# A graph network kernel: degrees inverted in the first phase instead of the second, and TensorE's node-block steps moved one chunk later into the middle of a chunk

**Profiler page.** One profiled execution on the slowest core, in us unless ns is written; L12 is line 12 of the kernel. 1 busy time (PEld: TensorE's weight loads), 2 busy tenths in 40 slices (PEclk: granted clock), 3 DMA queues, 4 the chain that ended last, 5 costly groups with the idle time before them and its releaser, 6 DMA issues. The chain is left out here.

```text
span 2534.5 us, 46227 instructions
## 1 busy us (share of the span) xinstructions
PE 2093.7 (83%) x14169; PEld 1297.0 (51%) x14169; DVE 1694.6 (67%) x5470; ACT 636.4 (25%) x1117; POOL 1667.3 (66%) x1624
## 2 busy tenths in 40 slices
PE   8798999898999998984877788887787787786576
PEld 5465566565665665652444444444444444443436
DVE  5576577576575675665778778678787687677212
ACT  2233233333332333321222222122222122121111
POOL 1777777777777777735777777767767777763000
PEclk9999999999899999996988898888899899888756
DMA  2333333233232333312333333333333333221804
GB/s 59 89 85 81 79 87 86 77 90 80 77 87 76 90 83 81 85 54 77 94 94 94 85 92 98 86 90 93 86 95 94 87 96 97 70 69 29 339 25 169
DMA packets 217679, 228.59 MB, mean 90 GB/s; under 512 B 127597, under 2 KB 138990, under 8 KB 216002
## 3 DMA queue, kind: packets, MB, share of 16 engines
q1 hardware_dynamic: 162226, 170.94, 20.3%
q0 software_dynamic: 51584, 52.93, 11.4%
q10 hardware_dynamic: 3616, 1.69, 0.3%
HBM read 172.98 MB, written 52.41 MB: 89 GB/s over the span
## 5 line engine op out<-in xcount | busy, mean ns | idle before, releaser
L598 POOL DMA_INDIRECT arena<-send_tab,idx_ring x812 | 833.0, 1026 | 377.8 <-issue 265.5
L598 POOL DMA_INDIRECT more_slots<-send_tab,idx_ring x800 | 821.3, 1027 | 262.8 <-issue 258.5
L1546 DVE TENSOR_REDUCE var_buf<-arena 128x8 f32<-128x520 f32 x303 | 209.6, 693 | 361.1 <-ACT arena L785 360.8
L780 ACT ACTIVATE arena<-ps_pre,packed 128x512 f32<-128x512 f32 x303 | 208.3, 687 | 889.3 <-PE ps_pre L1058 622.3
L1521 DVE TENSOR_SCALAR arena<-arena,now_key 128x950 bf16<-128x950 f16 x808 | 384.1, 482 | 5.7 <-PE ps_zt L997 2.7
L1079 PEld LDWEIGHTS ps_seg<-arena 128*64 128x64 f32 x4848 | 291.4, 146 | 186.4 <-issue 180.6
L1016 PE MATMUL ps_y<-w_bd,arena 128*128 128x128 f32 x2424 | 377.8, 303 | 0.0
L1016 PEld LDWEIGHTS ps_y<-w_bd,arena 128*128 128x128 f32 x2424 | 317.2, 204 | 75.6 <-issue 75.6
L1079 PE MATMUL ps_seg<-arena 128*64 128x64 f32 x4848 | 334.2, 236 | 0.2 <-DVE agg L1575 0.2
L785 ACT ACTIVATE arena<-ps_y 128x512 f32<-128x512 f32 x303 | 181.0, 597 | 497.0 <-PE ps_y L1016 495.2
L1058 PE MATMUL ps_pre<-arena,packed 128*128 128x512 f32 x404 | 266.2, 745 | 3.0 <-ACT arena L791 3.0
(11 more groups left out here) (210 smaller groups left out, 2312.7 us busy)
## 6 DMA issues: line engine op xcount, KB each, us to landing
arena<-rel_dram SPq DMA_DIRECT2D x202, 228.0 KB
arena<-pairs_dram SPq DMA_DIRECT2D x9, 3087.5 KB, 15.1
e_dram<-arena SPq DMA_DIRECT2D x101, 256.0 KB
arena<-e_dram SPq DMA_DIRECT2D x101, 256.0 KB
pairs_dram<-arena SPq DMA_DIRECT2D x88, 237.5 KB
arena<-send_tab,idx_ring POOLq DMA_INDIRECT x812
more_slots<-send_tab,idx_ring POOLq DMA_INDIRECT x800
prw_ring<-recv_parts SPq DMA_DIRECT2D x404, 14.2 KB
```

The costliest lines, as they stand in the source:

```text
L598: nc.gpsimd.indirect_dma_start(out=g_deep[c % SLOTS][:, t, :], out_offset=None, in_=tab, in_offset=bass.IndirectOffsetOnAxis(ap=idx_ring[u ...
L780: nc.scalar.activation(h_buf[i], ps_pre[i][:, :], ACT.Silu, bias=bias).then_inc(h, 1)
L1546: v.tensor_reduce(out=var_buf[:, i * TILES:(i + 1) * TILES], in_=sq_buf[i][:, :, :], axis=AX.X, op=ALU.add).then_inc(done, 1)
```

**Old kernel.**

| | before |
|---|---|
| time, median of 3 | 2539.1 us (2537.76 to 2541.25) |
| the profiled execution | 2536.66 us, span 2534.5 us, mean granted clock 0.895 |
| TensorE busy | 2093.7 us (83%) |
| VectorE busy | 1694.6 us (67%) |
| GpSimd busy | 1667.3 us (66%) |
| ScalarE busy | 636.4 us (25%) |
| inversion, maximum (L1593) | 100 x 128x32, 18.1 us |
| inversion, reciprocal (L1595) | 100 x 128x32, 35.3 us |

**Reference program.**

```python
n = _ln(_mlp(node_feat, ...)); e = _ln(_mlp(edge_feat, ...))
for s in range(2):
    ce = concatenate([e, n[senders], n[receivers]], axis=-1)
    e = e + _ln(_mlp(ce, edge_blk...))
    agg = segment_sum(e, receivers, num_segments=N)
    n = n + _ln(_mlp(concatenate([n, agg]), node_blk...))
y = _mlp(n, dec...)
x = _layernorm(x + y)
# SAGE, twice:
msg_sum = segment_sum(x[src], dst, N)
deg = segment_sum(ones, dst, N)
h = msg_sum / maximum(deg, 1.0)[:, None] @ W_l + b + x @ W_r
# out = _layernorm(x + sage(relu(sage(x))))
```

**Modification.** The inversion takes 64 columns at a time. Those of the first six blocks are inverted in the first phase, from eight chunks after the block's last chunk, and those of the last block at chunks 8 and on of the second phase; TensorE's `node_step` calls for chunk c - 1 are made in the body of chunk c, in the first phase between the transposes (`back`) and `enc_pre`, in the second between `second` and `count_pairs`. The other engines' steps stay where they were.

```diff
--- before.py
+++ after.py
@@ -49,10 +49,10 @@
 SETS = 3
 GROUPS = [range(0, NCH % SPAN)] + [range(c, c + SPAN) for c in range(NCH % SPAN, NCH, SPAN)]
 HOME = len(GROUPS) - 1
-RDEG = 32
+RDEG = 64
 
 assert sum(TILES_OF) == NT and HALF == TILES * D and HI0 * WIN <= 512 and WROWS <= P
-assert SPAN * WIN <= 512 and NT * D_NODE <= 512 and RDEG * (NCH - 1) >= NT * P
+assert SPAN * WIN <= 512 and NT * D_NODE <= 512
 
 
 
@@ -358,6 +358,13 @@
                 j = c - READY[b] - 2
                 if 0 <= j < STEPS[p]:
                     yield b, j
+
+        def to_invert(p, c):
+
+            for b in range(NB):
+                i = c - (READY[b] + 8 if b < NB - 1 else 8)
+                if p == (b == NB - 1) and 0 <= i < TILES_OF[b] * P // RDEG:
+                    yield b, FIRST_TILE[b] * P + i * RDEG
 
         END = NCH + 1
         LAST = [READY[-1] + 2 + n for n in STEPS]
@@ -1107,6 +1114,7 @@
 
                 def body(c, k, u):
                     first, enc, nxt, now, old = (chunk(c, k, u, d) for d in (3, 2, 1, 0, -1))
+                    steps = [] if g else list(at_step(p, c - 1))
                     if p == 0:
                         if enc:
                             second(0, s["enc_h"], s["enc_z"], s["enc_y"], enc[0])
@@ -1117,6 +1125,8 @@
                             back(0, s["enc_z"], s["enc_e"], s["enc_zt"], nxt[0], z_enc[nxt[2]])
                         if old:
                             back(1, s["blk_z"], s["blk_e1"], s["blk_zt"], old[0], z_blk[old[2]])
+                        for b, j in steps:
+                            node_step(0, 0, b, j)
                         if first:
                             enc_pre(*first)
                         if old:
@@ -1132,12 +1142,11 @@
                             seg(*summing)
                         if p == 1 and nxt:
                             second(1, s["blk_h"], s["blk_z"], s["blk_y"], nxt[0])
+                        for b, j in steps:
+                            node_step(1, 0, b, j)
                         if p == 1 and now and not g:
                             for half in range(2):
                                 count_pairs(half, *now)
-                    if not g:
-                        for b, j in at_step(p, c):
-                            node_step(p, 0, b, j)
 
                 if g:
                     rounds(pe, *((1, 3), (1, 1), (0, 0), (0, 0))[p], body)
@@ -1145,7 +1154,7 @@
                         for j in range(STEPS[p]):
                             node_step(p, 1, b, j)
                 else:
-                    every((3, 1)[p], body, LAST[p])
+                    every((3, 1)[p], body, LAST[p] + 1)
 
             def weigh(p):
 
@@ -1588,10 +1597,11 @@
                         v.tensor_tensor(tgt, tgt, src, ALU.add).then_inc(s["added"], 1)
                         dve.wait_ge(s["added"], c * NSW + w + 1)
 
-                def invert(c):
-                    cols = rdeg[:, c * RDEG:(c + 1) * RDEG]
+                def invert(b, lo):
+                    cols = rdeg[:, lo:lo + RDEG]
+                    dve.wait_ge(nb["deg"], b + 1)
                     v.tensor_scalar(cols, cols, 1.0, None, ALU.max).then_inc(nb["inverted"], 1)
-                    dve.wait_ge(nb["inverted"], c + 1)
+                    dve.wait_ge(nb["inverted"], lo // RDEG + 1)
                     v.reciprocal(cols, cols)
 
                 def normal(lo, hi, fill, at):
@@ -1637,6 +1647,9 @@
                         add_up(old[0])
                     for b, j in steps:
                         node_step(0, b, j)
+                    if not g:
+                        for b, lo in to_invert(0, c):
+                            invert(b, lo)
 
                 def body_b(c, k, u):
                     new, nxt, now, old = (chunk(c, k, u, d) for d in (2, 1, 0, -1))
@@ -1663,8 +1676,9 @@
                             sums_one_hot(*nxt)
                     for b, j in steps:
                         normal_step(1, b, j)
-                    if now and not g and c < NCH - 1:
-                        invert(c)
+                    if not g:
+                        for b, lo in to_invert(1, c):
+                            invert(b, lo)
                     for b, j in steps:
                         node_step(1, b, j)
 
```

**Estimate beforehand.** TensorE was taken to bound the first phase, with GpSimd's gathers a close second limit in the second; 30 + 38 = 68 us off 2539 us gives about 2471 us, 8 in 10 between 2435 and 2500 us.

**Effect.** Change in run time: -3.3%.

| | before | changed |
|---|---|---|
| time, median of the runs beside each other | 2540.18 us | 2455.33 us (2454.36 to 2458.29) |
| ratio, 95% interval | | 0.9666 (0.965 to 0.9683) |
| span of the profiled execution | 2534.5 us | 2452.3 us |
| TensorE busy | 2093.7 us | 2068.7 us |
| GpSimd busy | 1667.3 us | 1649.2 us |

The kernel is 3.3% faster, 85 us. In the changed kernel the lines of TensorE's `node_step` and of the gathers stand 7 lower (L961 is L968, L1039 is L1046, L598 is L605), and those of VectorE's loop 9 lower (L1512 is L1521, L1575 is L1584).

The account below looks back on a forecast made before the run.

Parts of the forecast that it names:

- The gathers as the floor: Second phase: once step waits go, gathers bind; 0.042 us less each is 34 us, the rest returning as waits at L1039.
- the second phase, 38 us predicted: Second phase: 97.5 us of longest step waits go, gathers then bind; 34 us from gathers plus a little from lighter VectorE.
- First phase: 30 us predicted: First phase: TensorE is the limit; of 34.1 us of step waits 30 us recovered, nothing charged for about 50 inversions.
- the lighter VectorE of the second phase: Second phase: VectorE sheds 100 inversion pairs (53.4 us busy), which shortens the way to the next activation a little.
- The way to the other side: Mid-chunk steps still lacking input hold up the chunk's chain, inversions delay the first phase: about 2549 us; slower 0.03.

**Why the prediction was right, and where its sizes were off.**

The forecast was 2471 us, 68 us less than before, from 30 us in the first phase and 38 us in the second; measured were 2455.3 us, 85 us less, inside the forecast range of 2435 to 2500 us.

**Main cause.** A node block's MLP runs as a series of steps, one a chunk. Before, TensorE took each step at the end of the very chunk at whose end ScalarE and VectorE make its input, and stood still for it: 44.5 us in the first phase and 125.3 us in the second. One chunk later the input lies ready. With this alone the kernel took 2475.7 us beside 2542.2 us, so it gives 66.5 us. That lateness is the cause, and not the place in the middle of a chunk, is shown by the kernel that took the steps one chunk later at the end of the chunk: 2448.65 us beside the same 2542.2 us, with the inversions moved as in the change. Moving the inversions alone gave 16.7 us. The sum, 83.2 us, is the 85 us of the whole within its uncertainty.

**The gathers as the floor: right, its last digit by luck.** The prediction said that in the second phase GpSimd's gathers of sender rows would bind at 1.364 us each, the rate of a 90 us stretch with no block under way, and that the rest of the freed waits would come back as gather waits. The changed kernel issues 733 gathers in 1000 us of the second phase, 1.364 us each, and TensorE's gather waits of that phase rose from 119.8 to 187.6 us. The agreement to the last digit is luck: another 90 us stretch of the kernel before with no step of a block (1680 to 1770 us) had 64 gathers and not 66, 1.406 us each, and variants of the changed kernel had 1.359 us (steps at the end of the chunk) and 1.350 us (no inversions). With a quarter of the gathers left out the changed kernel fell to 2215.7 us and the kernel before to 2426.0 us: with the floor out of the way the change would be worth 210 us.

**The term that was mis-sized: the second phase, 38 us predicted, 63 us measured.** The prediction took 1.406 us a gather from a single 90 us stretch with a block under way and applied the 0.042 us difference to all the gathers, 34 us. Over the phase the old kernel needed 1050 us for 736 gathers, 1.427 us each, so the difference is 0.063 us, or about 50 us for 800. It also read the slower rate as one of the gathers. For the most part it was GpSimd standing still: 0.050 of the 0.063 us is idle time between gathers, 0.013 us their own length. In those 1050 us of its second phase (1250 to 2300 us) the kernel before has 17 pauses of over 0.5 us between gathers, up to 4.9 us, where 0.30 us is usual, 37 us more in all; each ends within 17 us of a step wait of TensorE. A gather may start only when TensorE has read the rows of the chunk four earlier, so by the code a TensorE that stands still for a step ends up stopping GpSimd. The changed kernel has a single pause of over 0.5 us in 1000 us, and so has the kernel with TensorE's steps alone moved; with the inversions alone moved there are 18. So around the steps the gathers were not the floor before, TensorE was.

Another 15 us came at the end: from the start of the memset behind the last gather to the last block's first product took 42.5 us before and 27.4 us after. Before, TensorE had 164 products left there and waited 14.4 us for inputs of the sixth block's steps; after, it had 112 left and waited 1.1 us for them. GpSimd's two memsets, and the product from which each interval ends:

```profile
2305.61 2.46 POOL L653 MEMSET agg<- 128x2816 f32 x1
...
2348.08 1.54 PE L946 MATMUL ps_node<-n_fm,packed 65*64 65x384 f32 x2 [0.70 <-DVE agg L1575]
```

```profile
2236.69 2.47 POOL L660 MEMSET agg<- 128x2816 f32 x1
...
2264.04 1.54 PE L953 MATMUL ps_node<-n_fm,packed 65*64 65x384 f32 x2 [1.17 <-DVE agg L1584]
```

**First phase: 30 us predicted, 21 us measured, and by another way.** The prediction took TensorE as the only limit there, so that its step waits would come back as time one for one. They did not: in place of 37.4 us of step waits stand 37.1 us more of gather waits (10.0 us before, 47.1 us after), because the gathers of that phase, 613 in 780 us or 1.272 us each, already ran close to the 1.25 us of one whose start nothing delays. Idle time fell by only 4.9 us. What fell is TensorE's busy time, 794.5 to 778.4 us for the same products, at a granted clock of 0.97 instead of 0.94. A few waits of up to 3.6 us had become many of at most 1.4 us; that this is why the clock rose is read from the traces, not isolated. With a quarter of the gathers left out the same change shortened that phase from 854.9 to 780.7 us, by about 35 us of idle time and 39 us of busy time (one timing each): without the gathers' limit 30 us would have been too little.

**Inversions: the gain was forecast too small, and the way is another.** The prediction gave the lighter VectorE of the second phase 4 us, by a shorter way to the next activation. With the inversions alone moved the kernel took 2525.5 us beside 2542.2 us, 0.4 to 0.9% less, 16.7 us by the medians. With inversions in the second phase a gather there takes 1.072 us (kernel before) and 1.076 us (TensorE's steps alone moved), and without most of them 1.052 us (inversions alone moved) and 1.059 us (the change). Where the gathers set the pace, as they do once the steps are moved, 0.016 us in each of 800 gathers is 13 us of the 20 us between 2475.7 and 2455.3 us. With the inversions alone moved, a gather came every 1.417 instead of 1.427 us, 8 us for 800 gathers; where the rest of the 16.7 us came from is open. An inversion does not lengthen a gather by itself: the 26 gathers of the kernel before that start under a reciprocal take 0.97 us in the mean. The 88 that start under VectorE's one-hot comparison take 1.52 us, with 0.70 us of it left in the mean; in the changed kernel 90 start under it and take 1.34 us, with 0.51 us left. So it is the place of the comparison against the gathers that moved, and not surely by the inversions' load: with none at all a gather takes 1.041 us, though that kernel has only six fewer in the phase than the change.

**The way to the other side** was that a step in the middle of a chunk might still find its input missing and hold up the chunk's own chain. In the changed kernel no step waits until the last block of a phase, but for 1.1 us of the sixth block. The 44 inversions of the first phase, 32.9 us of VectorE (8.6 and 24.3 us), did not delay it: with all inversions left out that phase ended no earlier (1140.7 against 1137.9 us).

**What to carry to other kernels.**

A step of side work on the bottleneck engine should be taken one iteration after its producers make its input; where in that iteration it stands made no difference here. Before summing the waits that such a shift removes, look for the next stream behind them and price the new time by the rate at which it runs undisturbed, but take the old rate over the whole phase and not from one stretch. Look also at the gaps between that stream's instructions: where they grow beyond their usual length, the stream itself is being held back, and the shift frees it. Work on an engine with slack can still move the time of the kernel if it shifts what runs against an instruction that the critical path needs.

**What the hardware showed beyond what I expected.**

A gather on GpSimd takes 0.94 us with 0.30 us to the next when undisturbed, but 1.96 us when it starts just behind the start of VectorE's one-hot comparison; the longest of the changed kernel's second phase took 2.91 us. VectorE, then GpSimd, in the changed kernel (start, duration):

```profile
1511.15 1.21 DVE L1521 TENSOR_TENSOR arena<-arena 128x1024 bf16<-128x1024 f32 x1
```

```profile
1509.97 0.95 POOL L605 DMA_INDIRECT more_slots<-send_tab,idx_ring  x1 [0.30 <-issue]
1511.22 1.96 POOL L605 DMA_INDIRECT more_slots<-send_tab,idx_ring  x1 [0.30 <-issue]
1513.48 0.94 POOL L605 DMA_INDIRECT more_slots<-send_tab,idx_ring  x1 [0.30 <-issue]
```

The gather that starts 0.07 us after the one-hot comparison takes 1.02 us longer than its neighbours, nearly the 1.14 us for which the comparison still runs. The kernel before shows the same with its L1512:

```profile
1263.05 1.22 DVE L1512 TENSOR_TENSOR arena<-arena 128x1024 bf16<-128x1024 f32 x1
```

```profile
1263.48 1.60 POOL L598 DMA_INDIRECT arena<-send_tab,idx_ring  x1 [0.31 <-issue]
```

Here 0.79 us of the comparison were left and the gather took 0.66 us more. The 31 gathers of the kernel before that start under VectorE's normalisation of `ps_y` (L1551), which has one of its two inputs in PSUM, take 0.94 us. This is overlap read from the traces, not an experiment. The Trainium skill, "SBUF — State Buffer", section "Who interferes with whom", says that VectorE and GpSimd share one pair of SBUF ports under an exclusive lock, and that an instruction of VectorE with two SBUF inputs contends with a GpSimd instruction that reads SBUF. The rows above agree: the comparison has two SBUF inputs, the gather reads its row numbers from `idx_ring` in SBUF, and it is longer by 1.02 and 0.66 us where 1.14 and 0.79 us of the comparison were left. Whether it is held at reading the row numbers or at writing its descriptors, these rows don't separate.

TensorE's clock follows waits of a few microseconds too. In the kernel before, after the 6.73 us wait for `x_em`, the same two products and the same 16 products take 2.08 and 1.97 us, and one chunk later, with no wait before them, 1.12 and 1.15 us:

```profile
1489.88 1.02 PE L984 MATMUL ps_node<-ident,x_em 128*16 128x128 f32 x4 [6.73 <-DVE x_em L1458]
...
1492.25 2.08 PE L1058 MATMUL ps_pre<-arena,packed 128*128 128x512 f32 x2
1494.26 1.97 PE L1079 MATMUL ps_seg<-arena 128*64 128x64 f32 x16
...
1501.60 1.12 PE L1058 MATMUL ps_pre<-arena,packed 128*128 128x512 f32 x2
1502.66 1.15 PE L1079 MATMUL ps_seg<-arena 128*64 128x64 f32 x16
```

The granted clock was 0.51 from 1492.0 to 1496.3 us and 1.00 from there to 1504 us, the lower of TensorE's two levels (1.2 GHz) and then the upper (2.4 GHz). So a wait can cost more than its length: here the two groups alone add 1.78 us to the 6.73 us. In the changed kernel the same two groups took 1.12 and 1.15 us behind a gather wait of 2.00 us (at 1476.7 us), and 1.99 and 1.87 us behind one of 3.86 us (at 1488.3 us).
